# Graph attention and a routed FFN on one core: t rows of all tiles first, projections in pairs during scoring, normalising shared with GpSimd

## Chip, cores and metric

One NeuronCore of one Trainium2 chip. The metric is the device time in microseconds, the median of the runs. Matrix products and transposes run on TensorE (PE), elementwise work on VectorE (DVE), ScalarE (ACT) and GpSimd (POOL); SyncE (SP) issues most transfers.

## The reference

`x` is 4096 x 256, `adj` a 4096 x 4096 matrix of zeros and ones. The part that matters here is the first layer; an FFN with eight experts follows.

```python
xn = layernorm(x)
Wh = xn @ W                                   # 4096 x 256
e = leaky_relu((Wh @ a[:256])[:, None] + (Wh @ a[256:])[None, :], 0.2)
e = where(adj > 0 or on the diagonal, e, NEG_INF)
x = x + softmax(e, axis=1) @ Wh
...
x = x + top2_of_8_expert_ffn(layernorm(x))
```

## The kernel before

The rows of `x` are cut into T = 32 token tiles of 128. The kernel is written engine by engine: each engine has its own queue in program order, and every wait is a semaphore written out by hand. It has three stages: a prologue, the attention loop over 32 row tiles, and the FFN loop.

**What the prologue makes.** For every token tile it normalises the rows (statistics with `stats`, L1174; `moments`, L1181 to L1190, for a batch of tiles; GpSimd raises the variance to the power -0.5, L516; `normalise` on DVE, L1196, into four buffers `xn4`), transposes them on PE into PSUM, and ACT copies the transposed tile back to SBUF. From that come two things. The *t row*: one product with `wa_rep` (W times the second half of `a`, repeated over 128 rows, made by `project_a` on DVE) gives the column part of the scores, which ACT writes with two scales to `t_row` and `t2_row`. The *projection*: a product with `wcat` gives Wh and the row part s of the scores; ACT copies Wh as float16 to `wh[:, n, 0, :]` (or as float32 to `wh32` for the last 8 tiles) and DVE writes the remainder, float16 too, to `wh[:, n, 1, :]`; s goes to `s_col8`.

**How it is ordered before.** The first NE = 20 tiles go through one by one: `project_t`, `project` (Wh and t row together). The last 12 tiles go in 6 pairs that give only their t row (`pair_t`, `pair_row`, L701 and L712); their transposed tiles are kept in the weight buffers `wsp`. When all t rows are there, the 12 tiles are projected one by one (`project_late`, L725) into four PSUM tiles, while DVE and ACT score attention tile 0.

**Scoring a tile i**: DVE adds the t rows to s_i in two halves (`scores`, L1256), adds the mask and takes the row minimum (`masked`, L1264; `diagonal`, L1272, before it), ACT takes the exp in two halves (`exps`, L993). The mask itself is made by ACT from `adj` (`mask`, L942, two halves).

**The attention loop** (`attend(i)` on each engine): PE transposes the 32 blocks of the scored tile in four groups of eight (`p_transpose`, L754), ACT and DVE split them into two float16 halves (`p_hi`, L1001, `p_lo`, L1276), and PE multiplies them with Wh (`av`: three groups of 24 float16 products, L770 to L772, and one of 16 float32 passes, L774, the float32 block). The last two groups of tile i - 1 stand in PE's queue behind the first sixteen transposes of tile i. In the loop one chunk of the FFN's weights per tile is loaded (SP), cast (a POOL DMA, `cast_w`), split (`w_rest`, L532 on POOL, `w_scaled` on ACT) and stored.

Before, tile 1 is scored only in part when the loop begins; its second half, its mask and its exp are in `attend(0)`.

Of the kernel before, what the change touches and what calls it, by code (L numbers as in the profile page):

```python
# [5 lines left out]
ALU = mybir.AluOpType  # L6
# [7 lines left out]
P = 128  # L14
# [8 lines left out]
def build(nc, x, adj, gnn_w, gnn_a, w_r, b_r, ln_g, ln_b, w1, b1, w2, b2, out):  # L23
# [32 lines left out]
    NE = 5 * T // 8  # L56
    NP = (T - NE) // 2
# [28 lines left out]
    with ExitStack() as ctx:  # L86
# [150 lines left out]
        s_xn = sem("xn_done")  # L237
# [247 lines left out]
        def _(pool):  # L485
# [25 lines left out]
            for c in range(XC):  # L511
                cols = slice(c * TC, (c + 1) * TC)
                pool.wait_ge(s_var, c + 1)
                pool.tensor_scalar(rstd[:, cols], var[:, cols], 1.0, LN_EPS, ALU.mult, ALU.add).then_inc(s_ps, 1)
                pool.wait_ge(s_ps, 7 + c)
                pool.tensor_tensor(rstd[:, cols], rstd[:, cols], half_neg[:, cols], ALU.pow).then_inc(s_rstd, 1)  # L516

# [149 lines left out]
        def _(pe):  # L667
            pe.wait_ge(s_pc, 8)

            def project_t(i, k4):  # L670

                u = k4 % 2
                pe.wait_ge(s_xn, i + 1)
                if within(i, 2, T):
                    pe.wait_ge(s_xnt, i - 1)
                for k in range(KD):
                    m = pe.transpose(tp[u][:, k * P:(k + 1) * P], xn4[k4][:, k * P:(k + 1) * P], ident[:, :])
                m.then_inc(s_xnt_ps, 1)

            def project(i, u):  # L680

                pe.wait_ge(s_xnt, i + 1)
                if within(i, 2, T):
                    pe.wait_ge(s_whl, i - 1)
                    pe.wait_ge(s_tr, 2 * i - 2)
                for k in range(KD):
                    pe.matmul(tp[u][:, 512:512 + D + 2], xnt[u][:, k * P:(k + 1) * P], wcat[:, k, :],
                              start=(k == 0), stop=(k == KD - 1))
                for k in range(KD):
                    m = pe.matmul(acc[u][:, 0:P], wa_rep[:, k, :], xnt[u][:, k * P:(k + 1) * P],  # L690
                                  start=(k == 0), stop=(k == KD - 1))
                m.then_inc(s_wh, 1)

            def pair_t(p):

                u = p % 2
                pe.wait_ge(s_xn, NE + 2 * p + 2)
                pe.wait_ge(s_xnt, NE - 1 + p if p < 2 else NE + 2 * p - 2)
                for h in range(2):
                    for k in range(KD):  # L700
                        m = pe.transpose(tp[u][:, (h * KD + k) * P:(h * KD + k + 1) * P],  # L701
                                         xn4[(2 * p + h) % 4][:, k * P:(k + 1) * P], ident[:, :])
                    m.then_inc(s_xnt_ps, 1)

# [936 lines left out]
```

## Time and profile before

| | |
|---|---|
| median of 3 runs | 1008.5 us (1005.94 to 1010.67) |
| the profiled execution | 1008.74 us |
| its span | 1006.7 us |
| mean granted TensorE clock | 0.991 |

The profile is that of one execution. A timeline lists instructions in order of start; xN says that N alike are merged, and "[4.72 <-DVE wh L1243]" that the engine was idle for 4.72 us before it and that this instruction of DVE ended the wait. A busy time is the modelled time of the instruction; the next one of the same engine can start a little before its end.

### The profile page before, as it was taken

Reading aid. Unit: us, or ns where it says so; the run is one execution under the profiler, and the core shown is the slowest. Engines: PE = TensorE matmul, PEld = TensorE weight load, DVE = VectorE, ACT = ScalarE, POOL = GpSimd, SP = SyncE. Lnnn points to the kernel's source line nnn. Section 1 sums busy time; section 2 is a strip of 40 time slices with the busy share of each in tenths; the row PEclk is TensorE's granted clock in tenths of the full one; section 3 lists DMA queues with packets and bytes.
Section 4 is the critical chain, followed back from the end, with each engine's and each line's share of the span. In section 5 each row is a group of like instructions: output and inputs, shape, how many; then the busy total and the mean of one; then the engine's idle time right before and its main releaser. Section 6 shows DMA issues by size and latency. Waiting matters only on the chain. (4 is left out here: it accounts for less than half of the span.)

```text
span 1006.7 us, 23122 instructions
## 1 busy us (share of the span) xinstructions
PE 951.9 (95%) x7590; PEld 802.3 (80%) x7591; DVE 799.8 (79%) x1265; ACT 616.6 (61%) x926; POOL 637.7 (63%) x630
## 2 busy tenths in 40 slices
PE   5879899999999999999999999999999999999994
PEld 4768799899888989899889887777777777777763
DVE  6778999999999999999999646689567667667653
ACT  2777898788878788887878444433343343343441
POOL 2212233258386675858748548888888888888752
PEclk9998999999999999999999999999999999999998
DMA  8555788768778788687886888353333233233221
GB/s 272 97 157 136 204 305 244 231 211 261 269 211 262 240 238 290 197 285 246 231 260 196 306 340 289 49 155 65 49 52 61 42 48 57 42 47 49 39 38 21
DMA packets 92236, 170.97 MB, mean 170 GB/s; under 512 B 19952, under 2 KB 69360, under 8 KB 83824
## 3 DMA queue, kind: packets, MB, share of 16 engines
q1 hardware_dynamic: 58384, 134.07, 40.1%
q0 software_dynamic: 24048, 26.23, 16.6%
q10 hardware_dynamic: 9712, 9.45, 3.4%
q8 instruction: 57, 0.93, 0.4%
q14 instruction: 35, 0.29, 0.1%
HBM read 136.91 MB, written 41.19 MB: 177 GB/s over the span
## 5 line engine op out<-in xcount | busy, mean ns | idle before, releaser
L1116 ACT ACTIVATE hf<-tp,b_cols 128x256 f32<-128x256 f32 (+1 forms) x312 | 116.3, 459 | 176.4 <-PE tp L879 173.9
L770 PE MATMUL acc<-wh,pt_hi 128*128 128x256 f16 x768 | 209.8, 273 | 0.0
L771 PE MATMUL acc<-wh,pt_hi 128*128 128x256 f16 x768 | 209.8, 273 | 0.0
L772 PE MATMUL acc<-wh,pt_lo 128*128 128x256 f16 x768 | 209.7, 273 | 0.0
L532 POOL TENSOR_TENSOR x_late<-x_late,wsp 128x1024 f32<-128x1024 f32 x32 | 80.9, 2527 | 180.7 <-DMA x_late<-in_L_ffn_W 170.7
L895 PE MATMUL acc<-w_sb,h_hi 128*128 x568 | 170.9, 379 | 5.1 <-issue 3.8
L1256 DVE SCALAR_TENSOR_TENSOR sc<-t_row,s_col 128x2048 f32<-128x2048 f32 x64 | 164.2, 2566 | 7.8 <-PE tp L754 6.0
L638 POOL DMA_INDIRECT out<-y_sb,yidx x71 | 122.7, 1727 | 64.5 <-DVE y_sb L1571 37.6
L877 PE MATMUL tp<-x_hi,w_sb 128*128 128x256 f16 (+1 forms) x624 | 161.2, 264 | 1.8 <-ACT hf L1116 1.8
L879 PE MATMUL tp<-x_down,w_sb 128*128 128x256 f16 (+1 forms) x624 | 161.2, 264 | 0.0
L878 PE MATMUL tp<-x_lo,w_sb 128*128 128x256 f16 (+1 forms) x624 | 160.8, 263 | 0.0
L572 POOL DMA_INDIRECT rows_dram<-rows,slot x64 | 135.0, 2110 | 23.3 <-issue 16.6
L754 PE MATMUL tp<-ident,sc 128*128 128x128 f32 x1024 | 132.0, 277 | 16.4 <-DVE pt_lo L1276 7.2
L993 ACT ACTIVATE sc<-sc,mn 128x2048 f32<-128x2048 f32 x64 | 127.7, 2000 | 29.4 <-DVE mn L1264 29.4
L1264 DVE CUSTOM_DVE_ANT_0 sc<-sc,bias_sb 128x4096 f32<-128x4096 f32 x32 | 143.2, 4476 | 1.6 <-DVE sc L1256 0.2
L754 PEld LDWEIGHTS tp<-ident,sc 128*128 128x128 f32 x1024 | 117.1, 143 | 23.3 <-issue 9.6
L1276 DVE SCALAR_TENSOR_TENSOR pt_lo<-tp,pt_hi 128x1024 f16<-128x1024 f32 x96 | 113.9, 1207 | 23.8 <-ACT pt_hi L1001 23.8
L1001 ACT ACTIVATE pt_hi<-tp 128x1024 f16<-128x1024 f32 x96 | 95.0, 1017 | 61.6 <-PE tp L754 55.8
L942 ACT ACTIVATE bias_sb<-adj_sb,big 128x2048 bf16<-128x2048 f32 x64 | 127.9, 1998 | 0.0
L1540 DVE CAST x_hi<-xg 128x512 f16<-128x512 f32 (+1 forms) x39 | 21.7, 556 | 121.8 <-ACT xg L1105 117.6
L774 PE MATMUL acc<-wh,pt 128*128 128x256 f32 x512 | 115.8, 379 | 0.0
L613 POOL TENSOR_SCALAR dz<-xs,dump 128x1 f32<-128x1 f32 x71 | 107.1, 1995 | 10.5 <-DMA xs<-rows_dram 9.9
(218 smaller groups left out, 1809.1 us busy)
## 6 DMA issues: line engine op xcount, KB each, us to landing
adj_sb<-in_adj SPq DMA_DIRECT2D x64, 1024.0 KB, 6.6
x_late<-in_L_ffn_W SPq DMA_DIRECT2D x32, 512.0 KB, 9.5
wsplit_dram<-wsp SPq DMA_DIRECT2D x32, 512.0 KB, 7.8
w_sb<-wsplit_dram SPq DMA_DIRECT2D x32, 512.0 KB, 9.0
xs<-rows_dram ACTq DMA_DIRECT2D x32, 260.0 KB, 3.4
wsp<-in_L_ffn_W POOLq DMA_DIRECT2D x32, 256.0 KB, 4.6
x<-in_x SPq DMA_DIRECT2D x32, 128.0 KB, 8.3
out<-x SPq DMA_DIRECT2D x32, 128.0 KB, 9.3
```

The lines of the kernel that those rows point to most:

```text
L572: pool.indirect_dma_start(out=rows_dram[:, :], out_offset=bass.IndirectOffsetOnAxis(ap=slot[b % 2][:, k, c:c + 1], axis=0), in_=rows[:, RB ...
L754: m = pe.transpose(tp[g % 2][:, c * P:(c + 1) * P], sc[u][:, (GJ * g + c) * P:(GJ * g + c + 1) * P], ident[:, :])
L770: pe.matmul(o, pt_hi[g][:, cols], wh[:, j, 0, :], start=(j == 0), stop=False)
L771: pe.matmul(o, pt_hi[g][:, cols], wh[:, j, 1, :], start=False, stop=False)
L772: m = pe.matmul(o, pt_lo[g][:, cols], wh[:, j, 0, :], start=False, stop=False)
L877: pe.matmul(o, w_hi, x_hi[:, cols], start=(k == 0), stop=False)
L878: pe.matmul(o, w_hi, x_lo[:, cols], start=False, stop=False)
L879: m = pe.matmul(o, w_lo, x_down[:, cols], start=False, stop=(k == KD - 1))
L895: pe.matmul(acc[s][:, :], h_hi[u][:, (c * ns + s) * P:(c * ns + s + 1) * P], w_both, start=(c == 0), stop=False, skip_group_check=True)
L942: act.activation(bias_sb[u][:, cols], adj_sb[:, cols], ACT.Relu, bias=big[:, 0:1], scale=-3.0e38).then_inc(s_mk[h], 1)
L1256: dve.scalar_tensor_tensor(out=sc[u][:, cols], in0=t_row[:, cols], scalar=s_col8[:, bass.ds(n, 1)], in1=t2_row[:, cols], op0=ALU.add, op1= ...
L1264: dve.tensor_tensor_reduce(sc[u][:, :], sc[u][:, :], bias_sb[u][:, :], 1.0, 3.0e38, ALU.add, ALU.min, mn[u][:, 0:1]).then_inc(s_b, 1)
```

## The change

1. All 32 tiles give only t at first, in NP = 16 pairs. The transposed pairs are kept in `sc1` (pairs 0 to 3), in `wsp` (4 to 9) and in the `pt_hi` and `pt_lo` buffers (10 to 15).
2. Batches of 4, 4, 8, 8 and 8 tiles share moments and the power. DVE normalises the even rows' tiles of each pair, GpSimd the odd ones (`normalise_x`), and `scales(m + 1)` stands before the last odd tile of batch m.
3. All projections run in pairs of tiles (`project(j)`, 16 of them, in the order `late_pairs`): projection 0 behind the row product of pair 5, the others behind all t rows, alternating between the two halves of `tp0` and `tp1`.
4. While they run, DVE and ACT score the tiles 0 and 1 completely (ACT's exp of tile 1 moves to the regular place in `attend(0)`). The two halves of `mask(0)` stand among ACT's pair copies.
5. GpSimd's first weight subtraction moves behind the last projection.

The diff, cut to its core:

```diff
+        batches = [(0, 4), (4, 4), (8, 8), (16, 8), (24, 8)]
+        xnt_pair = [row_like(sc[1], at, 2 * D) for at in (0, 512, 3072, 3584)]
+        xnt_pair += [wsp[1 + p // 2][:, (p % 2) * 4 * D:(p % 2 + 1) * 4 * D].bitcast(F32) for p in range(6)]
+        xnt_pair += [b[:, :].bitcast(F32) for b in pt_hi + pt_lo]
+        late_pairs = [0, 1, 2, 3, 12, 13, 10, 11, 4, 5, 14, 15, 6, 7, 8, 9]
+        lows = [p < 2 * TS // 4 for p in late_pairs]
...
+            def normalise_x(i):
+                if i >= TC:
+                    pool.wait_ge(s_xnt_ps, i - TC + 1)
+                pool.tensor_scalar(xn4[i % TC][:, :], x_tile(i), mean[:, i:i + 1], rstd[:, i:i + 1],
+                                   ALU.subtract, ALU.mult).then_inc(s_xo, 1)
+
+            scales(0)
+            for m in range(len(batches)):
+                start, n = batches[m]
+                for i in range(start + 1, start + n, 2):
+                    if i == start + n - 1 and m + 1 < len(batches):
+                        scales(m + 1)
+                    normalise_x(i)
...
             cast_w(0, 0)
-            w_rest(0, 0)
             pool.wait_ge(s_wh, T)
             cast_w(0, 1)
+            w_rest(0, 0)
...
+            def project(j):
+
+                p = late_pairs[j]
+                if j > 0:
+                    pe.wait_ge(s_xnt, T)
+                if j > 2:
+                    pe.wait_ge(s_whh, 2 * (j - 1))
+                    pe.wait_ge(s_whl, 2 * sum(lows[:j - 1]))
+                for h in range(2):
+                    o = (xt_ps, rt_ps)[h][:, 0:D + 2] if j == 0 else tp[j % 2][:, h * 512:h * 512 + D + 2]
+                    for k in range(KD):
+                        m = pe.matmul(o, xnt_pair[p][:, h * D + k * P:h * D + (k + 1) * P], wcat[:, k, :],
+                                      start=(k == 0), stop=(k == KD - 1))
+                m.then_inc(s_wh, 2)
...
             pair_t(0)
+            pe.wait_ge(s_wa, 1)
             for p in range(NP):
                 if p + 1 < NP:
                     pair_t(p + 1)
                 pair_row(p)
+                if p == 5:
+                    project(0)
+            for j in range(1, NP):
+                project(j)
...
+            def wh_hi(j):
+                n = 2 * late_pairs[j]
+                ps = tp[j % 2][:, :].rearrange("p (h n) -> p h n", h=2)
+                act.wait_ge(s_wh, 2 * j + 2)
+                act.activation(s_col8[:, n:n + 2], ps[:, :, D], ACT.Copy, scale=SLOPE - 1.0)
+                act.activation(wh_of(n), ps[:, :, 0:D], ACT.Copy).then_inc(s_whh, 2)
...
             for p in range(NP):
                 if p + 1 < NP:
                     pair_t(p + 1)
                 pair_row(p)
+                if p == 6:
+                    wh_first()
+                if p == 8 or p == 12:
+                    mask(0, 0, p // 4 - 2)
...
+            for j in range(1, NP):
+                if j == 6 or j == 7:
+                    exps(0, 0, j - 6)
+                wh_hi(j)
+                if j == 4 or j == 7:
+                    mask(1, 1, j // 7)
...
+            next_stats(0, 4)
+            moments(0)
+            next_stats(4, 8)
             dve.wait_ge(s_rstd, 1)
             dve.wait_ge(s_mean, 1)
+            normalise(0)
+            project_a()
+            moments(1)
+            normalise(2)
+            next_stats(8, 12)
+            dve.wait_ge(s_rstd, 2)
+            dve.wait_ge(s_mean, 2)
+            normalise(4)
+            next_stats(12, 16)
+            moments(2)
+            normalise(6)
...
+            lo_first()
             diagonal(0, 0)
+            scores(0, 0, 0)
+            wh_lo(1)
+            wh_lo(2)
+            scores(0, 0, 1)
+            wh_lo(3)
             masked(0, 0)
+            wh_lo(6)
+            wh_lo(7)
             scores(1, 1, 0)
+            wh_lo(8)
+            wh_lo(9)
+            scores(1, 1, 1)
+            diagonal(1, 1)
+            masked(1, 1)
+            for j in range(12, NP):
+                wh_lo(j)
```

Two places in the order of instructions. The first is DVE's queue from the first `diagonal` on (L1272 before, L1256 after), with what each instruction waits for. Before:

```order
L1272 TENSOR_TENSOR bias_sb<-bias_sb,off_diag 128x128 [waits mask_half_done1,mask_half_done0,ffn_params_loaded]
L1256 SCALAR_TENSOR_TENSOR sc<-t_row,s_col 128x2048 [waits wh_lo_done,t_row_part_done] x2
L1264 ISA sc,mn<-sc,bias_sb 128x4096 [waits scores_half_done,diagonal_unmasked]
L1264 ISA mn 128x1
L1256 SCALAR_TENSOR_TENSOR sc<-t_row,s_col 128x2048 [waits wh_lo_done]
L1243 TENSOR_TENSOR wh<-acc,wh 128x256 [waits wh_hi_done] x2
L1243 TENSOR_TENSOR wh<-xt_ps,wh 128x256 [waits wh_hi_done]
L1243 TENSOR_TENSOR wh<-rt_ps,wh 128x256 [waits wh_hi_done]
L1272 TENSOR_TENSOR bias_sb<-bias_sb,off_diag 128x128 [waits mask_half_done1,mask_half_done0]
L1276 SCALAR_TENSOR_TENSOR pt_lo<-tp,pt_hi 128x1024 [waits p_hi_done] x2
L1256 SCALAR_TENSOR_TENSOR sc<-t_row,s_col 128x2048 [waits wh_lo_done]
L1276 SCALAR_TENSOR_TENSOR pt_lo<-tp,pt_hi 128x1024 [waits p_hi_done]
```

After (L1220 and L1226 are `lo_first` and `wh_lo`, L1240 `scores`, L1248 `masked`):

```order
L1220 TENSOR_TENSOR wh<-xt_ps,wh 128x256 [waits wh_hi_done,ffn_params_loaded]
L1220 TENSOR_TENSOR wh<-rt_ps,wh 128x256
L1256 TENSOR_TENSOR bias_sb<-bias_sb,off_diag 128x128 [waits mask_half_done1,mask_half_done0]
L1240 SCALAR_TENSOR_TENSOR sc<-t_row,s_col 128x2048 [waits wh_hi_done,t_row_part_done]
L1226 TENSOR_TENSOR wh<-tp,wh 128x2x256 [waits wh_hi_done] x2
L1240 SCALAR_TENSOR_TENSOR sc<-t_row,s_col 128x2048 [waits wh_hi_done,t_row_part_done]
L1226 TENSOR_TENSOR wh<-tp,wh 128x2x256 [waits wh_hi_done]
L1248 ISA sc,mn<-sc,bias_sb 128x4096 [waits scores_half_done,diagonal_unmasked]
L1248 ISA mn 128x1
L1226 TENSOR_TENSOR wh<-tp,wh 128x2x256 [waits wh_hi_done] x2
L1240 SCALAR_TENSOR_TENSOR sc<-t_row,s_col 128x2048 [waits wh_in_psum]
L1226 TENSOR_TENSOR wh<-tp,wh 128x2x256 [waits wh_hi_done] x2
```

Before, four remainders stand between the first half of scores(1) and the loop's copies. After, each `wh_lo`, which two projections later on PE wait for, stands behind scoring, and the second half of scores(0) stands behind two of them.

The second place is GpSimd's queue at the start, from the last power to the second weight cast before (L516 the power, L526 `cast_w`, L532 `w_rest`):

```order
L514 TENSOR_SCALAR sc<-sc 128x4 [waits ln_var_done]
L516 TENSOR_TENSOR sc<-sc,half_neg 128x4 [waits pool_step]
L526 DMA wsp<-in_L_ffn_W 128x1024
L532 TENSOR_TENSOR x_late<-x_late,wsp 128x1024 [waits w_chunk_hi_loaded0,w_chunk_loaded0]
L526 DMA wsp<-in_L_ffn_W 128x1024 [waits wh_in_psum]
```

After (L510 and L512 are `scales`, L519 `normalise_x`), from the first power on:

```order
L510 TENSOR_SCALAR sc<-sc 128x4 [waits ln_var_done]
L512 TENSOR_TENSOR sc<-sc,half_neg 128x4 [waits pool_step]
L519 TENSOR_SCALAR rows<-sc 128x256 [waits rstd_done,ln_mean_done]
L510 TENSOR_SCALAR sc<-sc 128x4 [waits ln_var_done]
L512 TENSOR_TENSOR sc<-sc,half_neg 128x4 [waits pool_step]
L519 TENSOR_SCALAR sc<-sc 128x256 [waits rstd_done,ln_mean_done]
L519 TENSOR_SCALAR rows<-sc 128x256 [waits xnt_in_psum]
L510 TENSOR_SCALAR sc<-sc 128x8 [waits ln_var_done]
L512 TENSOR_TENSOR sc<-sc,half_neg 128x8 [waits pool_step]
L519 TENSOR_SCALAR sc<-sc 128x256 [waits xnt_in_psum,rstd_done,ln_mean_done]
L519 TENSOR_SCALAR rows<-sc 128x256 [waits xnt_in_psum]
L519 TENSOR_SCALAR sc<-sc 128x256 [waits xnt_in_psum]
```

Before, GpSimd had only the powers here. After, its sixteen normalises lie between them, and each power of a batch stands ahead of the last odd tile of the batch before.

## Rows read from the trace of the kernel before

**Rows 1.** The page: span, and part 1, busy time of each engine.

```profile
span 1006.7 us, 23122 instructions
PE 951.9 (95%) x7590; PEld 802.3 (80%) x7591; DVE 799.8 (79%) x1265; ACT 616.6 (61%) x926; POOL 637.7 (63%) x630
```

**Rows 2.** Timeline of PE, 60 to 140 us (start us, us, engine, line, operation).

```profile
75.16 3.67 PE L754 MATMUL tp<-ident,sc 128*128 128x128 f32 x16 [4.72 <-DVE wh L1243]
...
94.38 1.91 PE L754 MATMUL tp<-ident,sc 128*128 128x128 f32 x16
...
98.79 0.27 PE L770 MATMUL acc<-wh,pt_hi 128*128 128x256 f16 x1
...
101.41 1.04 PE L754 MATMUL tp<-ident,sc 128*128 128x128 f32 x8
...
112.19 3.62 PE L774 MATMUL acc<-wh,pt 128*128 128x256 f32 x16
```

**Rows 3.** DMA issues from 2.3 to 2.8 us (line, issuer, KB, us to landing).

```profile
sc<-in_x SPq DMA_DIRECT2D x1, 512.0 KB, 7.8
```

**Rows 4.** Timeline of all engines, 0 to 30 us.

```profile
2.40 1.60 SPq L376 DMA_DIRECT2D sc<-in_x  x3
...
6.74 0.17 DVE L1181 TENSOR_TENSOR sc<-sc 128x4 f32<-128x4 f32 x1
...
8.10 0.43 DVE L1166 CUSTOM_DVE_ANT_0 sc<-rows,sc 128x256 f32<-128x256 f32 x1 [0.38 <-DMA sc<-in_L_gnn_a]
...
10.22 1.41 DVE L1174 BATCH_NORM_STATS2 sc<-sc 128x6 f32<-128x256 f32 x4
...
12.29 1.09 PE L677 MATMUL tp<-ident,rows 128*128 128x128 f32 x4 [12.29 <-DVE rows L1196]
```

**Rows 5.** Groups of POOL instructions by form (busy us, mean ns | idle before).

```profile
L613 POOL TENSOR_SCALAR dz<-xs,dump 128x1 f32<-128x1 f32 x71 | 107.1, 1995 | 10.5 <-DMA xs<-rows_dram 9.9 <-issue 0.5
L532 POOL TENSOR_TENSOR x_late<-x_late,wsp 128x1024 f32<-128x1024 f32 x32 | 80.9, 2527 | 180.7 <-DMA x_late<-in_L_ffn_W 170.7 <-DMA wsp<-in_L_ffn_W 9.8
...
L542 POOL TENSOR_TENSOR rs<-va,half_neg 128x8 f32<-128x8 f32 x8 | 13.4, 1673 | 0.7
...
L491 POOL MEMSET zrow<- 128x520 f32 x1 | 0.5, 536 | 0.0
```

**Rows 6.** Timeline of ACT, 52 to 76 us.

```profile
58.05 0.60 ACT L958 ACTIVATE wsp<-tp 128x512 f32<-128x512 f32 x1
...
60.16 0.38 ACT L964 ACTIVATE t_row<-acc 128x256 f32<-128x256 f32 x1
...
62.97 2.00 ACT L942 ACTIVATE bias_sb<-adj_sb,big 128x2048 bf16<-128x2048 f32 x1
...
69.24 2.00 ACT L993 ACTIVATE sc<-sc,mn 128x2048 f32<-128x2048 f32 x1 [0.70 <-DVE mn L1264]
```

**Rows 7.** Timeline of PE, 52 to 64 us.

```profile
61.56 1.03 PE L725 MATMUL xt_ps<-rows,wsp 128*128 128x258 f32 x4
62.44 1.03 PE L725 MATMUL rt_ps<-rows,wsp 128*128 128x258 f32 x4
```

**Rows 8.** Timeline of DVE, 56 to 90 us.

```profile
60.57 2.35 DVE L1256 SCALAR_TENSOR_TENSOR sc<-t_row,s_col 128x2048 f32<-128x2048 f32 x1 [1.64 <-ACT t_row L964]
63.13 6.07 DVE L1264 CUSTOM_DVE_ANT_0 sc<-sc,bias_sb 128x4096 f32<-128x4096 f32 x1 [0.21 <-DVE sc L1256]
...
71.70 0.76 DVE L1243 TENSOR_TENSOR wh<-acc,wh 128x256 f16<-128x256 f32 x2 [0.23 <-ACT wh L972]
...
84.47 4.41 DVE L1264 CUSTOM_DVE_ANT_0 sc<-sc,bias_sb 128x4096 f32<-128x4096 f32 x1
```

**Rows 9.** Busy time by stretch: PE, PEld, DVE, ACT, POOL, then PEclk, DMA, GB/s.

```profile
70.00:71.00 1.00, 0.44 (x3) 0.04 (x1) 1.00 (x1) 1.00 (x1) 0.23 (x1) 1.00 0.88 352
72.00:73.00 1.00, 0.00 (x0) 0.00 (x0) 0.46 (x2) 1.00 (x1) 0.00 (x0) 0.93 0.94 386
...
82.00:83.00 1.00, 1.00 (x6) 0.73 (x5) 1.00 (x1) 1.00 (x2) 0.00 (x0) 0.50 1.38 186
```

More of the change, by code:

```diff
@@ L668, in _ @@
             pe.wait_ge(s_pc, 8)
[L670 to L692, printed above, removed]
             def pair_t(p):
                 u = p % 2
-                pe.wait_ge(s_xn, NE + 2 * p + 2)
-                pe.wait_ge(s_xnt, NE - 1 + p if p < 2 else NE + 2 * p - 2)
+                pe.wait_ge(s_xn, p + 1)
+                pe.wait_ge(s_xo, p + 1)
+                if p > 1:
+                    pe.wait_ge(s_xnt, 2 * p - 2)
                 for h in range(2):
@@ L1190, in moments, with normalise @@
                 dve.tensor_scalar(m, m, 0.5, None, ALU.mult).then_inc(s_mean, 1)
-            def normalise(i, k):
-                if within(i, TC, T):
+            def normalise(i):
+                if i >= TC:
                     dve.wait_ge(s_xnt_ps, i - TC + 1)
-                dve.tensor_scalar(xn4[k][:, :], x_tile(i), mean[:, i:i + 1], rstd[:, i:i + 1],
+                dve.tensor_scalar(xn4[i % TC][:, :], x_tile(i), mean[:, i:i + 1], rstd[:, i:i + 1],
                                   ALU.subtract, ALU.mult).then_inc(s_xn, 1)
-            def first_steps(c, start):
-                more = c + 1 < XC
-                for k in range(min(TC, T + 2 - start)):
-                    if k == 0 and more:
-                        moments(c + 1)
-                    if k == 2 and more:
-                        dve.wait_ge(s_rstd, c + 2)
-                        dve.wait_ge(s_mean, c + 2)
-                    first_step(start + k, k)
-                    if c + 2 < XC:
-                        stats(start + k + 2 * TC)
-                if c == 0:
-                    for d in range(3, XC):
-                        dve.wait_ge(s_x[d], 16)
@@ L1231, in _, with next_stats @@
-            dve.wait_ge(s_x[2], 16)
+            def next_stats(first, last):
+                for i in range(first, min(last, T)):
+                    if i % TC == 0:
+                        dve.wait_ge(s_x[i // TC], 16)
+                    stats(i)
+            next_stats(0, 4)
+            moments(0)
+            next_stats(4, 8)
             dve.wait_ge(s_rstd, 1)
             dve.wait_ge(s_mean, 1)
-            for i in range(2):
-                normalise(i, i)
-            chunks(first_steps)
+            normalise(0)
@@ new lines, in _ @@
+            project_a()
[8 more added lines that the diff above has]
+            normalise(6)
+            for m in range(2, len(batches)):
+                start = batches[m][0]
+                next_stats(start + 8, start + 11)
+                dve.wait_ge(s_rstd, m + 1)
+                dve.wait_ge(s_mean, m + 1)
+                normalise(start)
+                next_stats(start + 11, start + 14)
+                normalise(start + 2)
+                next_stats(start + 14, start + 16)
+                if m + 1 < len(batches):
+                    moments(m + 1)
+                normalise(start + 4)
+                normalise(start + 6)
@@ L1403, in attend @@
                 here = in_batch(b)
-                if ahead:
+                if i > 0 and ahead:
                     diagonal(i + 1, v)
@@ L1407, in attend @@
                     row_sum(i - 1, v)
-                if i > 1 and ahead:
+                if i > 0 and ahead:
                     masked(i + 1, v)
@@ L1439, in attend @@
                     moments1(i - 1)
-                if 0 < i < T:
+                if now:
                     p_lo(i, 2)
```

156 lines of the change are left out of this document (44 added, 112 removed).

## Prediction

> **What bounds the kernel now.** I read the page first, then the granted clock by stretch, then the timelines of the first 130 us. The page shows PE busy for 95% of a span of 1006.7 us [rows 1]: once the attention tiles run, the end is set by PE, and a change in front of them is worth what it moves the moment at which PE runs full. PE's timeline shows where that is [rows 2]. Tile 0's transposes begin at 75.16 after an idle time of 4.72 us, tile 1's only at 94.38, and the float32 block of tile 1 at 112.19. From 112.19 on PE goes on practically without a gap, one tile in about 15 us. So I use 112.19 as the mark: what the change adds to or takes from it, it adds to or takes from the end, because everything behind it (attention loop, weights, FFN) is released by progress and is left as it was. Two things cost the old start its time: the t rows are complete only at 60.54 (60.16 + 0.38 [rows 6]), and tile 1 is scored after tile 0 has started, so 37.0 us lie between tile 0's start and the mark.
>
> The sum is made against the profiled execution, 1008.74 us, 0.24 above the median of the three runs.
>
> **The change, part by part.**
>
> *1. The first pairs.* DVE's order now has the statistics of tiles 4 to 7 ahead of the first normalise. Chunk 1 of x is issued at 2.40 and lands 7.8 us later, at 10.2 [rows 3, 4]; before, DVE spent that time on the vectors of a, from 8.10 until the statistics at 10.22 (2.0 us), and now it idles and does them later. Chain on DVE from 10.2: four statistics 1.4 (10.22 row), normalise(0) 0.35 (taken like one statistics instruction of the same width), the vectors of a 2.0, moments 1.0 (from 6.74 to about 7.7), normalise 0.35, statistics 1.4, normalise 0.35, statistics 1.4, moments of eight tiles 1.0: 19.6. There GpSimd raises eight columns to the power -0.5: 0.35 + 1.67 for the 128x8 form [rows 5], until 21.7. Only then can it normalise tile 7.
>
> *2. GpSimd's normalise.* No row shows this form. From below: the memset of 520 columns took 0.54, so 256 columns are at least 0.3. From above: the tensor-tensor of 1024 columns averages 2.53, a quarter of that is 0.63; and the farthest row, a 128x1 tensor-scalar with pointers like this one, averages 2.0 us while VectorE runs the FFN's copies [rows 5]. I take 0.55, nearest to the two rows that scale with columns, so pair 3 (tiles 6, 7) is ready at 22.3.
>
> *3. PE through the t rows.* From 22.3 PE has 13 sets of four transposes at 0.44 (eight take 1.04 with their drain [rows 2]), 14 row products of four passes at 0.88 (the distance between 61.56 and 62.44 [rows 7]) and one projection of two tiles, 1.76: 19.8, until 42.1. DVE (two statistics, a normalise, a quarter of the moments: 1.3 a pair) and GpSimd (0.55 and a quarter of 2.0: 1.05) keep up with PE's 1.32. The two halves of mask(0), 2.0 each [rows 6], now stand among ACT's pair copies (0.60) and hold the copy behind them; with one pair in hand about 1.7 of each shows at PE: 45.5. The last t row is then at 46.3, 14 us sooner than 60.54.
>
> *4. Fifteen projections in place of the last twelve tiles.* Back to back, at 1.76, they take 26.4. They do not stay back to back, since projection j waits for ACT's and DVE's copies of j-2, and these stand in the queues behind scoring. In DVE's order the second half of scores(0) is behind wh_lo(2): projection 2 ends at 49.0, its copy on ACT takes 0.66 and wh_lo about 0.7 (two of half the width took 0.76 [rows 8]), so 50.6; scores 2.3, wh_lo(3) until 53.5: projection 5 is held by 1.0. Then masked(0), 4.41 (it took 6.07 while GpSimd's weight subtraction ran beside it [rows 8]; that one is now moved behind the projections), to 57.95; ACT's exp of 2.0 [rows 6] is ahead of wh_hi(6): 60.6, wh_lo(6) 61.3, and projection 8 is held by 2.5. The second exp holds projection 9 by 0.8, scores(1) projection 10 by 1.2, and masked(1), 69.9 to 74.3, projection 14 by 1.15. Sum of the holds: 6.65. So 45.5 + 26.4 + 6.65, plus 1.6 for the last pair's copies: tile 0's transposes start at **80.1**, 4.9 later than now.
>
> *5. From there to the mark.* Tile 1 is scored already, so ACT's queue leads: transposes 1.1, two copies 1.9, mask 1.9, both exps 3.9, copy, weight copy, mask, copy 4.7: 13.5 us. Then PE: tile 1's last 24 transposes (0.87 per eight) and tile 2's first sixteen (1.75); four blocks of 24 products, one of tile 0 and three of tile 1, 2.62 each (98.79 to 101.41); tile 0's float32 block, 3.5 [rows 2]: 18.4. The mark is at 80.1 + 31.9 = 112.0, against 112.19: **-0.2**.
>
> *6. The slow start of PE.* At 12.29 four transposes took 1.09 where they take about 0.5 later [rows 4, 2]. The new PE program has little to do before 22, so more of its early work falls into that state; between nothing and four pairs at double time, 0 to 5; I take 1.0, because it is waiting for DVE and GpSimd until 22.3 in any case.
>
> At no cost: SP's weight loads (released by the transposes, now earlier), GpSimd's first weight cast and subtraction (they move past the projections to about 80, and ACT wants the result at 90). If GpSimd came 10 us late, ACT's weight copy would hold the copy behind it.
>
> Sum: 1008.74 - 0.2 + 1.0 = **1009.5 us**, no change that can be told: a measurement of this kernel tells about 0.5%, 5 us, from none.
>
> **The rivals.**
>
> *The holds vanish (faster).* If the copies fall into the gaps of scoring, PE bounds the stage: no 6.65, 1002.9 us; if ACT also absorbs the two masks, 3.4 less, 999.5. For it: PE's work is the larger one, and VectorE and ScalarE have slack in total. Against it: both queues are in order, and the exp stands ahead of wh_hi(6) by the program.
>
> *PE falls to its lower clock (slower).* PE's records show it: idle from 70.44 on, the granted clock left 1.0 within the stretch from 72 to 73 and was still 0.50, 1.2 instead of 2.4 GHz, in the stretch from 82 to 83 [rows 9]. The new order has idle times of 2.5 us ahead of projection 8 and 1.6 ahead of tile 0. Projections 8 and 9 at half speed bring wh_lo(9), and with it masked(1), 2.6 later: 1012.1. A second fall at tile 0 costs half of the 8 us that the old one lasted, 4.0: 1016.1. It decides from the point where both happen. The Trainium skill ("TensorE: Matmul & The Clock Gate", A second HAM failure mode) tells of kernels whose short pauses between groups of matmuls make the clock swing; by that rule both falls are to be expected, 1016.1; the row shows one fall, after a longer pause.
>
> *GpSimd becomes the bound (slower).* From normalising tile 7 at 21.7 it has 13 normalises and two powers of 2.05. PE is done with pair 14 at about 41; GpSimd bounds from some 1.2 us a tile. At the 2.0 of the farthest row it ends at 51.9, and the t rows come 7.7 later: 1017.2. For it: the same operation ranges up to 2.0 [rows 5]. The Trainium skill ("GPSIMD Engine Reference", Key points) says that the engine shares its SBUF interfaces with VectorE and suffers from instructions there with two SBUF inputs or in a 2-port mode; the 6.07 beside the 4.41 agrees, for the other side. Against it: in these 20 us DVE runs one-input instructions almost alone.
>
> **How the numbers follow.** Forecast 0.45, no holds 0.26, clock 0.17 (0.09 for one fall only, 0.08 for both), GpSimd 0.12. Faster by over 0.5%: 0.26. Within: 0.45 + 0.09 = 0.54. Slower: 0.08 + 0.12 = 0.20. The range goes from the no-holds case with masks absorbed, 1000, to the GpSimd case, 1017; between them lie the bounds of part 6. The likeliest case alone is 1006 to 1013.
>
> **What would show it.** Right: the statistics of tile 4 at 10.2 with DVE idle before; last t row at 45 to 48; PE idle ahead of projections 5, 8, 9, 10 and 14, the longest ahead of 8; tile 0's transposes near 80 and tile 1's float32 block near 112. Wrong: GpSimd's normalise at over 1.2 us; tile 0's transposes before 76; or a clock of 0.5 after 55 us.

## The result, and the profile after

The changed kernel takes 1011.77 us (median of 19 runs, 1008.41 to 1016.68) against 1008.5 us before (median of 19, 1003.95 to 1013.65): ratio 1.0032, 95% interval 1.0016 to 1.0048, or +1.6 to +4.8 us. That is within the 0.5% called no change, at the slower side of it. The profiled execution took 1008.72 us, near the fastest of its runs.

The page of the changed kernel, span and busy time, beside [rows 1]:

```profile
span 1006.9 us, 22940 instructions
PE 949.3 (94%) x7550; PEld 797.3 (79%) x7551; DVE 787.5 (78%) x1197; ACT 613.8 (61%) x886; POOL 640.0 (64%) x640
```

The records show 40 matmuls and 68 VectorE instructions fewer, and a span 0.2 us longer. The timeline of PE shows where the start stands (start us, us, engine, line, operation, idle time before and what ended it), beside [rows 2, 4]:

```profile
11.63 1.09 PE L691 MATMUL tp<-ident,rows 128*128 128x128 f32 x4 [11.63 <-DVE rows L1175]
17.51 1.09 PE L691 MATMUL tp<-ident,sc 128*128 128x128 f32 x4 [4.79 <-POOL sc L519]
...
22.65 0.60 PE L691 MATMUL tp<-ident,sc 128*128 128x128 f32 x4
...
36.80 0.63 PE L691 MATMUL tp<-ident,sc 128*128 128x128 f32 x4 [1.35 <-issue]
...
46.14 5.53 PE L717 MATMUL tp<-rows,sc 128*128 128x258 f32 x24
...
54.28 1.98 PE L717 MATMUL tp<-rows,pt_lo 128*128 128x258 f32 x8 [0.88 <-DVE wh L1226]
...
62.09 1.98 PE L717 MATMUL tp<-rows,wsp 128*128 128x258 f32 x8 [2.34 <-DVE wh L1226]
64.62 1.98 PE L717 MATMUL tp<-rows,wsp 128*128 128x258 f32 x8 [0.55 <-DVE wh L1226]
67.48 3.72 PE L717 MATMUL tp<-rows,pt_lo 128*128 128x258 f32 x16 [0.88 <-DVE wh L1226]
...
75.85 3.73 PE L717 MATMUL tp<-rows,wsp 128*128 128x258 f32 x16 [1.16 <-DVE wh L1226]
81.12 1.97 PE L742 MATMUL tp<-ident,sc 128*128 128x128 f32 x16 [1.55 <-DVE wh L1226]
...
113.11 3.62 PE L762 MATMUL acc<-wh,pt 128*128 128x256 f32 x16
...
589.84 3.62 PE L762 MATMUL acc<-wh,pt 128*128 128x256 f32 x16
```

The first transposes come at 11.63 (12.29 before), the second pair waits 4.79 us for GpSimd, from 22.65 on the pairs run without such a wait, and the projections start at 46.14. Then PE waits ahead of projections 5, 8, 9, 10 and 14, 5.8 us in all, each time for a remainder on VectorE. Tile 0's transposes come 6.0 us later than before (75.16), and the mark, tile 1's float32 block, 0.92 later (112.19). ScalarE's timeline gives the two halves of mask(0), the end of the t rows and the first exponential, beside [rows 6]:

```profile
34.73 2.00 ACT L927 ACTIVATE bias_sb<-adj_sb,big 128x2048 bf16<-128x2048 f32 x1
...
41.59 2.01 ACT L927 ACTIVATE bias_sb<-adj_sb,big 128x2048 bf16<-128x2048 f32 x1
...
46.62 0.38 ACT L939 ACTIVATE t_row<-acc 128x256 f32<-128x256 f32 x1
...
58.51 2.00 ACT L974 ACTIVATE sc<-sc,mn 128x2048 f32<-128x2048 f32 x1 [1.55 <-DVE mn L1248]
```

The t rows are complete at 47.0, 13.5 us sooner than before (60.54). From there to tile 0's transposes it was 14.6 us and is now 34.1: the projections moved from beside the t rows to behind them. The exponential at 58.51 stands ahead of the copy that projection 8 waits for, the longest of the five holds. GpSimd's timeline has the operation that no row of before showed:

```profile
21.05 1.23 POOL L519 TENSOR_SCALAR sc<-sc 128x256 f32<-128x256 f32 x1 [0.17 <-issue]
...
35.31 1.38 POOL L519 TENSOR_SCALAR sc<-x_late,sc 128x256 f32<-128x256 f32 x1 [0.17 <-issue]
...
40.33 1.25 POOL L519 TENSOR_SCALAR sc<-x_late,sc 128x256 f32<-128x256 f32 x1
```

A normalise takes 1.22 to 1.38 us, and from 21.05 on GpSimd works, with no pause over 0.2 us, until 41.6.

What is left is the loop. In this profile it gives the 0.92 back: tile 31's float32 block starts at 589.84, before at 590.12:

```profile
590.12 3.62 PE L774 MATMUL acc<-wh,pt 128*128 128x256 f32 x16
```

But other runs of the same kernel are up to 8 us longer. So the experiments had two questions: what the holds at the start cost, and what makes the loop's length vary.

### The profile page after: what moved, and what is told of

Read it like the earlier page. It is cut to its first block and busy times, and to the rows that moved or that the text cites. A ratio compares the mean times of both kernels' runs of the same rounds, so it can differ in the third digit from the quotient of the medians.

```text
span 1006.9 us, 22940 instructions
## 1 busy us (share of the span) xinstructions
PE 949.3 (94%) x7550; PEld 797.3 (79%) x7551; DVE 787.5 (78%) x1197; ACT 613.8 (61%) x886; POOL 640.0 (64%) x640
## 5 line engine op out<-in xcount | busy, mean ns | idle before, releaser
L544 POOL TENSOR_TENSOR x_late<-x_late,wsp 128x1024 f32<-128x1024 f32 x32 | 79.3, 2479 | 179.7 <-DMA x_late<-in_L_ffn_W 174.1
L1240 DVE SCALAR_TENSOR_TENSOR sc<-t_row,s_col 128x2048 f32<-128x2048 f32 x64 | 166.2, 2596 | 4.5 <-PE tp L742 4.4
L650 POOL DMA_INDIRECT out<-y_sb,yidx x71 | 120.1, 1691 | 65.9 <-DVE y_sb L1561 33.4
L1248 DVE CUSTOM_DVE_ANT_0 sc<-sc,bias_sb 128x4096 f32<-128x4096 f32 x32 | 141.6, 4424 | 2.0 <-issue 0.4
L584 POOL DMA_INDIRECT rows_dram<-rows,slot x64 | 123.3, 1927 | 23.2 <-issue 16.6
L742 PEld LDWEIGHTS tp<-ident,sc 128*128 128x128 f32 x1024 | 114.9, 141 | 17.5 <-ACT pt L982 6.8
L1530 DVE CAST x_hi<-xg 128x512 f16<-128x512 f32 (+1 forms) x39 | 19.6, 502 | 124.4 <-ACT xg L1083 115.8
L883 PE MATMUL acc<-w_sb,h_lo 128*128 x568 | 113.0, 273 | 0.0
```

The source lines that it names most:

```text
L742: m = pe.transpose(tp[g % 2][:, c * P:(c + 1) * P], sc[u][:, (GJ * g + c) * P:(GJ * g + c + 1) * P], ident[:, :])
L883: m = pe.matmul(acc[s][:, 0:D], h_lo[u][:, (c * ns + s) * P:(c * ns + s + 1) * P], w_hi, start=False, stop=(c == HC - 1), skip_group_check ...
L1240: dve.scalar_tensor_tensor(out=sc[u][:, cols], in0=t_row[:, cols], scalar=s_col8[:, bass.ds(n, 1)], in1=t2_row[:, cols], op0=ALU.add, op1= ...
L1248: dve.tensor_tensor_reduce(sc[u][:, :], sc[u][:, :], bias_sb[u][:, :], 1.0, 3.0e38, ALU.add, ALU.min, mn[u][:, 0:1]).then_inc(s_b, 1)
```

## The experiments

In the table, **start** is the beginning of tile 1's float32 block, **loop** the time from there to tile 31's block, **tail** the rest of the span; all from the profiled execution, us. "Long scores" are the scores on VectorE (128x2048, 2.34 us) of over 2.7 us between 115 and 600 us. The median and the ratio are of the timed runs. Ratio and interval are those on record, against the old kernel's runs of the same session, whose median was 1008.5 us for the changed kernel, 1008.16 for e1 to e4, 1007.69 for e5 to e8 and 1009.81 for e9 to e12; they differ by up to 0.2% from the quotient of the medians.

| kernel | start | loop | tail | long scores | median | ratio to before, 95% interval |
|---|---|---|---|---|---|---|
| before | 112.19 | 477.93 | 416.58 | 8 | 1008.5 | |
| before, again (e12) | 112.19 | 479.50 | 416.82 | 7 | 1010.55 | one run |
| changed | 113.11 | 476.73 | 417.07 | 9 | 1011.77 | 1.0032 [1.0016, 1.0048] |
| changed, again (e1) | 114.55 | 480.38 | 417.06 | 12 | 1012.68 | 1.0032 [1.0016, 1.0049] |
| four places (e2) | 111.22 | 477.52 | 416.89 | 9 | 1007.99 | 1.0005 [0.9989, 1.0021] |
| and new order (e3) | 105.96 | 481.93 | 416.87 | 15 | 1005.21 | 0.9966 [0.9949, 0.9983] |
| VectorE normalises all (e4) | 113.64 | 480.64 | 416.85 | 12 | 1014.62 | 1.0070 [1.0044, 1.0097] |
| early mask and exps too (e8) | 103.27 | 481.52 | 417.14 | 12 | 1000.66 | 0.9936 [0.9915, 0.9957] |
| changed, gate (e5) | 114.44 | 466.20 | 417.11 | 0 | 1000.34 | 0.9943 [0.9921, 0.9965] |
| before, gate (e6) | 118.64 | 465.85 | 416.59 | 0 | 1003.32 | 0.9962 [0.9946, 0.9977] |
| before, gate from tile 1 on (e9) | 110.96 | 465.86 | 416.79 | 0 | 995.61 | 0.9867 [0.9843, 0.9891] |
| new order, gate (e7) | 106.41 | 466.20 | 417.13 | 0 | 991.60 | 0.9857 [0.9835, 0.9880] |
| all together, gate (e10) | 102.49 | 466.18 | 416.93 | 0 | 987.73 | 0.9784 [0.9760, 0.9809] |
| GpSimd normalises twice (e11) | 133.62 | 481.10 | 416.98 | 11 | 1031.32 | 1.0216 [1.0174, 1.0257] |

### e1: the changed kernel once more

> The changed kernel once more, for a second profile. Theory (the start alone sets the difference): the last t row at 47.0 us, tile 0's transposes at 81.1, tile 1's float32 block at 113.1, each within 0.5, clock 1.00 throughout, and the difference to the kernel before is what the float32 blocks show, about +0.9 us (ratio 1.001). Rival 1 (TensorE falls to its lower level where it is held, in some executions): a stretch at 0.50 between 46 and 100 us, the float32 block of tile 1 at 115 to 118, ratio 1.003 to 1.004. Rival 2 (the loop's own stalls differ from one execution to the next): the float32 block of tile 1 as before, but the blocks of tiles 10 to 31 1 to 3 us away from the first profile.

The stretches around projection 8 of this second profile (us; PE, PEld, DVE, ACT, POOL busy; PEclk, DMA share, GB/s), and PE's timeline there:

```profile
62.00:63.00 1.00, 0.37 (x2) 0.38 (x3) 0.48 (x1) 1.00 (x1) 0.00 (x0) 1.00 0.00 0
63.00:64.00 1.00, 1.00 (x5) 0.85 (x4) 0.00 (x0) 1.00 (x4) 0.00 (x0) 0.73 0.00 0
64.00:66.00 2.00, 2.00 (x6) 1.47 (x6) 1.68 (x2) 2.00 (x3) 0.00 (x0) 0.50 0.00 0
66.00:67.00 1.00, 1.00 (x5) 0.79 (x3) 1.00 (x1) 0.66 (x3) 0.00 (x0) 0.57 0.00 0
```

```profile
46.67 5.53 PE L717 MATMUL tp<-rows,sc 128*128 128x258 f32 x24
...
62.63 5.41 PE L717 MATMUL tp<-rows,wsp 128*128 128x258 f32 x16 [2.34 <-DVE wh L1226]
...
77.28 3.73 PE L717 MATMUL tp<-rows,wsp 128*128 128x258 f32 x16 [2.05 <-DVE wh L1226]
82.55 1.97 PE L742 MATMUL tp<-ident,sc 128*128 128x128 f32 x16 [1.55 <-DVE wh L1226]
114.55 3.62 PE L762 MATMUL acc<-wh,pt 128*128 128x256 f32 x16
```

After the 2.34 us of waiting the clock fell to 0.50 (1.2 GHz) for 3.4 us, so the 16 passes of projections 8 and 9 took 5.41 for 3.65. The waits ahead of 9 and 10 went in that, and the one ahead of 14 grew from 1.16 to 2.05. Of the 1.44 us by which the mark is later, 0.53 were there already at 46.67, ahead of the fall, and 0.9 came from the fall. So rival 1's fall happens, at a third of the 2.6 us that the prediction gave it; the block stays below rival 1's 115 to 118. The other 3.6 us of this profile are loop: rival 2. The profile of e5, which has the same start, shows the fall too; the first one did not.

### e2 and e3: four places, then another order

```diff
-                if j > 2:
-                    pe.wait_ge(s_whh, 2 * (j - 1))
-                    pe.wait_ge(s_whl, 2 * sum(lows[:j - 1]))
+                if j > 2:
+                    done = 1 if j == 3 else j - 3
+                    pe.wait_ge(s_whh, 2 * done)
+                    pe.wait_ge(s_whl, 2 * sum(lows[:done]))
...
-                    o = (xt_ps, rt_ps)[h][:, 0:D + 2] if j == 0 else tp[j % 2][:, h * 512:h * 512 + D + 2]
+                    o = ps_at(j, h)[:, 0:D + 2]
```

`ps_at` turns through tp[1], tp[0], xt_ps with rt_ps, and acc; the copies read the same place. e3 adds VectorE's order: both scores of tile 0 first, masked(0) after wh_lo(2), both scores of tile 1 ahead of wh_lo(6) to wh_lo(9); and ScalarE's mask(1) after projections 3 and 8.

> The late projections rotate over four places of PSUM instead of two, so that each waits for the copies of the projection four back, not two; nothing else. Theory (the holds are waits for a place, 5.8 us in all): TensorE is held 0 to 1 us between its projections 3 and 13, the last three are then held by ScalarE's copies, tile 0's transposes come at 76 to 79 (for 81.1) and tile 1's float32 block at 109 to 111 (for 113.1); ratio to the kernel before 0.998 to 1.001. Rival 1 (copies on ScalarE and VectorE set the pace whatever the places): tile 0's transposes within 1 us of 81.1. Rival 2 (the loop swallows it): the block of tile 1 earlier by 3, the ratio still 1.002 to 1.005.

> Four places as in the run before, and VectorE's list put otherwise: both halves of tile 0's scores, its masking right after the second remainder, both halves of tile 1's scores before the last four remainders; ScalarE builds tile 1's mask after projections 3 and 8. Theory (what is left after the places is the order of the copies): no hold over 0.5 us, tile 0's transposes at 74 to 76, tile 1's float32 block at 105 to 108, ratio 0.993 to 0.996. Rival 1 (ScalarE's work between the last t row and the last copy sets the end): transposes at 77 to 79 as with the four places alone, ratio 0.998 to 1.001. Rival 2 (the loop swallows it): ratio over 1.000 with the block of tile 1 at 108 or earlier.

e2, PE's timeline:

```profile
78.08 3.15 PE L751 MATMUL tp<-ident,sc 128*128 128x128 f32 x16 [2.83 <-DVE wh L1242]
```

The waits between the projections shrink from 5.8 to 1.8 us, where the theory had 0 to 1. The transposes at 78.08 and the ratio of 1.0005 lie in its ranges, the start of 111.22 is 0.2 above. Behind the 2.83 us of waiting for the last remainder the clock fell to 0.50, at 78.68 and for 6.8 us: the second fall that the prediction's clock rival named, here in a kernel whose projections use other places. e3, PE's timeline:

```profile
73.96 1.97 PE L751 MATMUL tp<-ident,sc 128*128 128x128 f32 x16 [1.67 <-DVE wh L1242]
...
105.96 3.62 PE L771 MATMUL acc<-wh,pt 128*128 128x256 f32 x16
...
587.89 3.62 PE L771 MATMUL acc<-wh,pt 128*128 128x256 f32 x16
```

No wait is left between the projections, only the 1.67 for the last remainder, and the start is 7.2 us sooner than the change's. The holds were waits for a place, set by the order of two queues. But at tile 31 only 2.2 us of the 6.2 gained on the kernel before were left in this profile, and the ratio, 0.9966, stands just above the forecast of 0.993 to 0.996: the loop had taken the rest.

### e4 and e11: GpSimd's normalise, taken away and doubled

```diff
-                        scales(m + 1)
-                    normalise_x(i)
+                        scales(m + 1)
...
+                for n, done in ((i, s_xn), (i + 1, s_xo)):
+                    if n >= TC:
+                        dve.wait_ge(s_xnt_ps, n - TC + 1)
+                    dve.tensor_scalar(xn4[n % TC][:, :], x_tile(n), mean[:, n:n + 1], rstd[:, n:n + 1],
+                                      ALU.subtract, ALU.mult).then_inc(done, 1)
```

(that is e4; in e11 GpSimd's instruction stands there twice, with a semaphore between)

> VectorE normalises both rows of each pair; GpSimd keeps the scales alone. One part of the change undone. Theory (TensorE sets the pace of the t rows from 22.7 us on, GpSimd's normalising is covered): last t row at 46 to 48 us (47.0), tile 0's transposes at 80 to 82, ratio to the kernel before 1.001 to 1.005. Rival 1 (GpSimd's help is needed, VectorE becomes the bound): 16 more at 0.40 us on VectorE come to 6.4 us, last t row at 49 to 53, ratio 1.006 to 1.010. Rival 2 (GpSimd's 1.2 to 1.4 us each held the first pairs): the second pair's transposes before 17.0 (17.5), last t row before 46.

> The changed kernel, GpSimd normalises each odd row twice (the same result): its price doubled, from 1.2 to 1.4 us to some 2.6. Theory (at 1.23 us a row GpSimd stands just at the pace of TensorE's pairs, 1.3 us, so nothing more is covered): the t rows wait for GpSimd, the last one at 58 to 63 us (47.0), tile 1's float32 block at 122 to 128, time 1020 to 1027. Rival (there is slack: GpSimd may run far ahead on its four buffers): last t row at 47 to 52, time 1011 to 1017.

e4, PE's timeline:

```profile
15.87 1.09 PE L690 MATMUL tp<-ident,sc 128*128 128x128 f32 x4 [2.34 <-DVE sc L1177]
...
46.66 5.53 PE L716 MATMUL tp<-rows,sc 128*128 128x258 f32 x24
```

The second pair comes 1.6 us sooner (rival 2 had that, but not the rest), PE then waits here and there for VectorE, by up to 0.86 us, and the projections start at 46.66: 0.5 us later than in the first profile of the changed kernel, and as in its second (46.67). GpSimd's share of the normalising is worth next to nothing at the start. The t rows, complete at 47.5, and the transposes at 81.65 are the theory's; the ratio lies in rival 1's range, and its interval overlaps the change's. Why the six runs lie that high isn't settled. The profiled one, with a mean clock of 0.996, shows nothing but a long loop; four of the others have 0.992 to 0.994 and lie between 1013.80 and 1018.82 us, so that falls of the clock are likely to be a part of it. e11, GpSimd's and PE's timelines:

```profile
31.57 1.23 POOL L520 TENSOR_SCALAR rows<-sc 128x256 f32<-128x256 f32 x1
32.90 1.22 POOL L523 TENSOR_SCALAR rows<-sc 128x256 f32<-128x256 f32 x1
```

```profile
31.69 0.63 PE L695 MATMUL tp<-ident,sc 128*128 128x128 f32 x4 [0.71 <-issue]
...
34.22 0.63 PE L695 MATMUL tp<-ident,rows 128*128 128x128 f32 x4 [1.04 <-issue]
...
64.05 5.53 PE L721 MATMUL tp<-rows,sc 128*128 128x258 f32 x24
```

At twice the price a pair takes 2.53 us (31.69 to 34.22) where it took 1.3, and the projections start 17.9 us later, for 16 x 1.3 = 21 us of added work: some 3 us of cover, no more. The clock fell in four places as well, so the last t row is complete at 64.9 (58 to 63 expected), the start is 20.5 us later (133.62, for 122 to 128) and the time above the forecast. GpSimd stood close to being the bound: in the changed kernel its last normalise ends at 41.58 and PE transposes the tile at 42.18, after the first half of the mask has held PE by 1.35.

### e5, e6, e9: the gate in the loop

By and large the loop's length goes with the long scores: 11 to 15 of them in the profiles of 480.4 to 481.9 us, 7 to 9 in those of 476.7 to 479.5, though not one by one (e12 has the fewest and 479.50). One of them in the changed kernel, VectorE and GpSimd on one timeline:

```profile
229.90 4.48 DVE L1240 SCALAR_TENSOR_TENSOR sc<-t_row,s_col 128x2048 f32<-128x2048 f32 x1
230.08 2.15 POOL L544 TENSOR_TENSOR x_late<-x_late,wsp 128x1024 f32<-128x1024 f32 x1
```

The scores take 2.34 + 2.14 while GpSimd subtracts a weight quarter in its own 2.15 us. When that happens depends on when the quarter's transfer lands: of GpSimd's 179.7 us of idle time ahead of these subtractions in the changed kernel, 174.1 end with the load of `x_late`. The gate waits for a point of VectorE's list instead:

```diff
-                if i + 1 < T:
-                    w_rest((i + 1) // CHUNKS, (i + 1) % CHUNKS)
                 if i % RB == 0 and in_batch(i // RB - 1):
                     row_scales(i // RB - 1)
+                if i + 1 < T:
+                    pool.wait_ge(s_b, min(i + 3, T))
+                    w_rest((i + 1) // CHUNKS, (i + 1) % CHUNKS)
```

> The changed kernel, but in the attention loop GpSimd subtracts a weight quarter (128x1024, some 2.15 us) only after the masking of the tile two ahead, when VectorE turns to PSUM, and makes the row scales ahead of it. Theory (the loop's wandering stalls are VectorE's scores waiting out that subtraction: in the profiles so far 8 to 15 scores of 56 took 4.3 to 4.5 us for 2.34, and the float32 blocks of tile 1 and tile 31 stand 476.7 to 481.9 us apart, the more the more such scores): at most 2 long scores, the two blocks 466 to 474 us apart, start as in the changed kernel (tile 1's block at 113 to 115), ratio to the kernel before 0.990 to 0.998 and its runs closer together than 4 us. Rival 1 (those scores are off the path, the stalls come from the router's chain): no long scores, but 476 to 482 us apart, ratio 1.001 to 1.005. Rival 2 (the later subtraction makes ScalarE's scaled copy or the cast's transfer late): distance over 482, ratio above 1.006.

> The same two lines in the kernel before the change. Theory: the loop (tile 1's block to tile 31's) comes to the same 466 to 474 us as in the run with the change, so that the two gated kernels differ by their starts alone: this one 0.9 us faster, 2.3 where the other falls to its lower clock; ratio to the kernel before 0.989 to 0.996. Rival (the change itself makes the loop slower, by another way than these collisions): this one faster by 2.5 us or more than the gated change, with starts 1 us apart.

e5, the same two engines, and then PE's waits from 115 to 600 us (us, times, longest), first of the changed kernel, then of e5:

```profile
217.09 4.43 DVE L1249 CUSTOM_DVE_ANT_0 sc<-sc,bias_sb 128x4096 f32<-128x4096 f32 x1
217.10 4.47 POOL L561 TENSOR_TENSOR g<-gs,rs 128x4 f32<-128x4 f32 x1
...
221.51 2.34 DVE L1261 SCALAR_TENSOR_TENSOR pt_lo<-tp,pt_hi 128x1024 f16<-128x1024 f32 x2
221.60 2.14 POOL L544 TENSOR_TENSOR x_late<-x_late,wsp 128x1024 f32<-128x1024 f32 x1
...
223.76 2.37 DVE L1241 SCALAR_TENSOR_TENSOR sc<-t_row,s_col 128x2048 f32<-128x2048 f32 x1
```

```profile
PE tp L742 <- ACT pt L982: 3.6, 7, 1.2
PE rt_ps L790 <- DVE oh L1332: 3.5, 5, 1.4
PE tp L742 <- DVE pt_lo L1260: 2.0, 6, 0.9
```

```profile
PE tp L863 <- ACT hf L1095: 1.8, 1, 1.8
PE rt_ps L791 <- DVE oh L1333: 0.3, 1, 0.3
PE tp L743 <- ACT pt L983: 0.2, 1, 0.2
```

The subtraction now runs beside two remainders that read PSUM, and neither slows the other. The 9 us of waits, named for ScalarE, VectorE's remainders and the router's chain, are 0.5 (the 1.8 stands behind the loop, in the FFN at 591.32); the loop is 466.2 us, and so it is in every kernel with the gate, 465.85 to 466.20. Rival 1 falls. The run does not tell the wait from the row scales that were moved ahead of it. The runs lie 4.1 us apart, just over what was expected, and they stand in the order of their mean clock: 998.67 at 0.996, 999.42 and 999.61 at 0.994, 1001.07 to 1002.80 at 0.991 to 0.993. With the loop steady, what still differs from run to run goes with the clock.

e6's start came out wrong: the gate of the first tile made ScalarE's scaled copy wait 7.3 us ahead of tile 1's exponentials, and PE 8.3; the time, 1003.32, lies 3.0 above e5's where 0.9 to 2.3 below was expected. e9 leaves that one out (`if 0 < i < T - 1` ahead of the wait).

> The kernel before with the gate from the second tile of the loop on: in the gated run of it the first gate made ScalarE's scaled copy of tile 1 wait 7.3 us ahead of tile 1's exponentials and TensorE 8.3, which is a mishap of the edit. Theory: tile 1's block at 111 to 113 instead of 118.6, loop 466 us, time 996 to 999, so 1 to 3 us below the gated changed kernel (1000.3): with the collisions gone the change costs what its start shows, and no more. Rival (the change gains where the loop is steady): time at or above 1000.3.

e9, PE's timeline:

```profile
74.34 3.29 PE L756 MATMUL tp<-ident,sc 128*128 128x128 f32 x16 [4.72 <-DVE wh L1245]
```

995.61 us: with the loop steady the change costs 4.7 us (1000.34 - 995.61, of two sessions), more than the 1 to 3 expected. The two profiled spans differ by 4.1: start 3.5, loop 0.3, tail 0.3. The start's 3.5 are the 0.92 of the first profile, 1.33 of the change's later variant with its fall, and 1.23 by which e9's start is ahead of the old one (112.19 to 110.96). The gate is not what brought these 1.23: 0.82 stand at tile 0's transposes already (74.34 for 75.16), ahead of the first gated instruction; the fall of the clock there lasted 3.4 us instead of 10.2, which gave 2.1 until tile 1's transposes; and a second fall of 3.4 at 105.5 took 1.7 back. So e6 was no measure of the change, and the rival that the change itself makes the loop slow has nothing for it in the gated loop (466.20 against 465.86).

### e7, e8, e10: the starts and the gate together

e8 adds to e3: exps(1) after projections 13 and 15, mask(0) after pairs 5 and 15, and with it `diagonal(0, 0)` behind wh_lo(2). e7 is e3 with the gate, e10 is e8 with it.

> Four places and the new order of VectorE's list, with the gate. Theory: tile 1's float32 block at 106.0 as without the gate, and now the whole 6 us of it arrive at the end: loop 466 to 474 us, ratio 0.983 to 0.991, 6 to 8 us below the gated change. Rival (an earlier start is lost in the loop whatever the collisions): below the gated change by less than 4 us.

> No gate. As the run with four places and the new order, and ScalarE exponentiates tile 1 between the late copies instead of in the loop, and tile 0's mask is built in halves after pairs 5 and 15 of the t rows instead of after 8 and 12. Theory (what bounds tile 1's block after the new order is ScalarE's list): tile 0's transposes at 70 to 74 us, tile 1's float32 block at 100 to 104, time 2 to 6 us below that run's, blurred by 2 us of collisions. Rival (the projections' own 26 us behind the last t row bound it): block at 105 to 107, time equal within 2 us.

> All edits together: four places, the new order, the early mask and exponentials, and the gate. Theory: tile 1's float32 block at 103 as without the gate, loop 466 us, time 987 to 990, 2 to 4 us below the four places with order and gate (991.6), ratio to the kernel before 0.980 to 0.985. Rival (the earlier mask and exponentials only move a wait): 991 to 993.

e10, PE's timeline:

```profile
102.49 3.62 PE L772 MATMUL acc<-wh,pt 128*128 128x256 f32 x16
...
568.67 3.62 PE L772 MATMUL acc<-wh,pt 128*128 128x256 f32 x16
```

All three came out close to the theories: e7 is 8.7 us below e5, for a start 8.0 sooner, a little more than the 6 to 8 expected; e8 4.6 below e3; e10 987.73 us, its ratio of 0.9784 just under the forecast 0.980 to 0.985, with runs from 987.44 to 987.99, all at a mean clock of 0.996. With the gate the time saved ahead of the mark arrives at the end; without it e3 kept 2.2 of 6.2 us in its profile.

### e12: the kernel before once more

> The kernel before once more, for a second profile of its start and of its loop. Theory: tile 1's block at 111 to 113; the loop, by the collisions it falls into, anywhere from 475 to 482 us, and the time follows from it (start, loop and 416.5 us behind it). Rival (its loop is always the shorter one): 477 to 478.5 again.

Start 112.19 to the digit, loop 479.50: the old kernel's loop varies too.

## Why the prediction was right, and where it was off

The verdict, no change that can be told, was right, and in the main for the stated reason: the t rows' gain is paid back by the projections behind them. The forecast of 1009.5 us is +0.8 on the profiled execution; the runs give +1.6 to +4.8. Point by point:

- **First pairs (1).** Statistics of tile 4 expected at 10.2, found at 9.81 after 2.06 us of idle time. Right. (The chain's terms add up to 19.45, not 19.6.)
- **GpSimd's normalise (2).** Taken at 0.55 us, measured 1.22 to 1.38: the scaling from the columns of a memset and a tensor-tensor failed, and it passed the point named as wrong, 1.2. That tile 7 was ready at 22.28, for 22.3, is luck: the power ended at 20.88 instead of 21.7, and the normalise took 0.7 more. Behind it the price did no harm, because GpSimd's 20.5 us of work lie beside as much of PE's; e11 shows some 3 us of cover, a narrow margin that the prediction had not worked out.
- **PE through the t rows (3).** From 22.65 (22.3), where PE came from its own slow row product at 20.95 and no longer waited for GpSimd; the masks hold 1.35 and 1.36 (1.7 each); last t row complete at 47.0 (46.3 for its start, found at 46.62). Right.
- **Projections (4).** The five holds stand where they were put, the longest ahead of 8: 0.88, 2.34, 0.55, 0.88, 1.16, in all 5.8 for 6.65. Transposes at 81.12 for 80.1: the projections start 0.6 later than assumed (46.14 for 45.5), and without the holds they take 27.6 us for 26.4 (81.12 - 1.55 - 5.8 - 46.14).
- **To the mark (5) and the slow start (6).** 31.99 us for 31.9. With the 1.0 of part 6 the mark was forecast at 113.0; it is 113.11. Transposes of 1.09 at 17.51 and 0.60 from 22.65 on are that slow start. It cost some 0.4 us, from tile 7's 22.28 to 22.65; the rest of the 1.0 stood in for projections that ran longer than assumed. So a part of this agreement is luck too.
- **What failed is the premise ahead of the parts**, that PE goes on from the mark "practically without a gap", so that what is won at the mark is won at the end. PE waits 9 to 14 us in the loop of the ungated kernels, and how long depends on where GpSimd's subtraction meets VectorE's scores. Their profiles have loops of 476.7 to 481.9 us. The row for it was there: the 6.07 for 4.41 [rows 8] was used once, for tile 0, and not carried into the 31 tiles behind.
- **The rivals.** The clock rival happened in two of three profiles with this start, at the place named, and with it a sign named as wrong, a clock of 0.5 after 55 us. There it cost 0.9 us where it was priced at 2.6: a fall of 3.4 us, where the old one lasted 10 [rows 9]. The timed runs show dearer ones. Of the changed kernel's 31 (19 and e1's 12), 19 have a mean clock of 0.996 or 0.997, as the profile without a fall, and 1011.0 us on average; the 12 with 0.990 to 0.995 average 1013.2. The difference of 2.2, between groups that each spread over some 6 to 8 us, is nearer to the price of 2.6 than to 0.9. The Trainium skill ("TensorE: Matmul & The Clock Gate", A second HAM failure mode) led to both falls and 1016.1; one profile shows none, two show one. GpSimd came near to being the bound. The holds did not vanish by themselves, but e3 shows what they were worth: 7.2 us of start.

Of the measured +3.2, the start explains 0.9 in the profile without a fall and 2.4 in the one with it, 0.5 of which stand ahead of the fall; the tail explains 0.2 to 0.5. The rest lies within the interval, the loop's own spread and the dearer falls. That the change lengthens the loop on average was not shown: the two ungated profiles of either kernel have the same mean loop (478.7 before, 478.6 changed).

## What to carry to other kernels

Splitting a stage so that its first result comes early pays only as far as the rest of the stage doesn't wait in another queue: ask which order on the copying engines, and how many places in PSUM, the postponed work will meet. Before a start is traded against the end, check that the steady loop behind it has no slack of its own that comes and goes: two profiles of the same kernel, and the spread of one instruction's duration (scores of 2.34 and 4.48 us), tell it. Then put the runs beside their mean clock: in e5, with the loop steady, the two go together. Where GpSimd and VectorE both read SBUF heavily, give the GpSimd work a fixed place beside VectorE instructions that read PSUM.

## What the runs showed of the hardware

- A VectorE instruction with both tensors in SBUF and a GpSimd tensor-tensor can shut each other out for up to the whole length of the other: 4.48 us for 2.34 beside a subtraction of 2.15. The Trainium skill ("SBUF — State Buffer", Who interferes with whom) calls this an exclusive lock that the one issued first holds; the lock agrees, but here VectorE's record begins 0.18 us before GpSimd's and VectorE is the one that waits. Beside it the gated run: remainders that read PSUM keep their 1.2 us, as that section says of instructions with one SBUF input.
- GpSimd's normalise of 128x256 takes 1.22 to 1.38 us where VectorE's takes 0.39 to 0.62, mostly 0.4.
- In five profiles with the same wait of 2.34 us ahead of projection 8, the clock fell behind it in three (e1, e5, e11) and stayed at 1.00 in two (the changed kernel, e4); each fall there lasted 3.4 us. Within the old start's wait of 4.7 us it fell each time, for 10.2 us in both ungated profiles, 6.8 in e6 and 3.4 in e9. In e3, e7, e8 and e10, whose longest wait from the projections to the mark is 1.67 us, it stayed at 1.00.
- Small GpSimd instructions are caught too: one on 128x4, which takes 0.19 us at its shortest in e5, took 4.47 while VectorE masked for 4.43 (217.09 and 217.10 in e5).
